# Attention of a fused block: values and sums of a step in one visit, four exponential buffers, step tables for the units

**Profile.** The page is one execution under the profiler, slowest core; times in us unless marked ns, Lnnn a source line. Parts: engine busy times, 40 slices in busy tenths (PEclk is TensorE's granted clock), DMA queues, the critical chain, the costliest instruction groups (busy, mean ns, idle before and its releaser), DMA issues. The chain is left out here.

```text
span 2037.2 us, 27228 instructions
## 1 busy us (share of the span) xinstructions
PE 1717.7 (84%) x9045; PEld 986.8 (48%) x9045; DVE 1200.2 (59%) x3270; ACT 667.0 (33%) x1376; POOL 419.0 (21%) x352
## 2 busy tenths in 40 slices
PE   4299999778999978899998878999982598889894
PEld 0276444657644456674445657444561243344441
DVE  2556887755678775577877656687777322222221
ACT  2313555122245521425552141455320122222221
POOL 2000111610001243000114300011343223333332
PEclk9698999989899998999999889899996798899997
DMA  8776312327731221763322167333214698889882
GB/s 352 277 201 178 64 74 69 111 90 215 198 72 74 69 99 66 216 191 84 106 69 88 48 201 204 84 76 109 88 47 140 184 261 239 246 234 268 238 209 40
DMA packets 105410, 299.60 MB, mean 147 GB/s; under 512 B 23590, under 2 KB 24242, under 8 KB 99222
## 3 DMA queue, kind: packets, MB, share of 16 engines
q1 hardware_dynamic: 94012, 271.17, 43.7%
q0 software_dynamic: 11264, 26.75, 6.5%
HBM read 221.85 MB, written 75.47 MB: 146 GB/s over the span
## 5 line engine op out<-in xcount | busy, mean ns | idle before, releaser
L1123 DVE CUSTOM_DVE_ANT_0 pD<-pD,mask 128x512 f32<-128x512 f32 (+3 forms) x512 | 284.5, 577 | 85.8 <-PE pD L1435 82.4
L846 ACT ACTIVATE p_buf<-pA 128x512 f32<-128x512 f32 (+3 forms) x512 | 242.4, 498 | 226.2 <-PE pA L1455 138.3
L729 POOL TENSOR_TENSOR od<-od,tmp 128x512 f32<-128x512 f32 x32 | 41.1, 1283 | 902.8 <-DVE tmp L1154 902.8
L1353 DVE SCALAR_TENSOR_TENSOR ye<-pC,gath,gbs 96x512 f32<-96x512 f32 x64 | 47.8, 747 | 275.1 <-DMA out<-ye,idu 261.1
L1610 PE MATMUL pA<-weg,gt 128*96 128x384 f32 x512 | 200.2, 540 | 0.9 <-ACT gt L877 0.6
L1451 PE MATMUL pA<-q_stk,k_stk 97*128 97x512 f32 (+3 forms) x512 | 199.1, 413 | 1.6 <-ACT p_buf L846 1.6
L1435 PE MATMUL pD<-k_stk,q_stk 97*128 97x512 f32 (+3 forms) x512 | 189.7, 391 | 2.1 <-DVE mx L1123 1.8
L1123 DVE CUSTOM_DVE_ANT_0 pB<-pB,mask 128x512 f32<-128x512 f32 (+3 forms) x256 | 149.3, 583 | 49.9 <-PE pB L1435 48.3
L1469 PE MATMUL pC<-p_buf,v_rows 128*32 128x512 f32 (+3 forms) x1536 | 166.7, 506 | 2.0 <-ACT od L481 2.0
L1469 PE MATMUL pC<-p_buf,ones 128*32 128x512 f32 (+3 forms) x1536 | 164.6, 501 | 0.0
L846 ACT ACTIVATE p_buf<-pB 128x512 f32<-128x512 f32 (+3 forms) x256 | 124.3, 485 | 100.7 <-PE pB L1455 96.9
(11 more groups left out here) (223 smaller groups left out, 2988.7 us busy)
## 6 DMA issues: line engine op xcount, KB each, us to landing
weg<-in_w_gu SPq DMA_DIRECT2D x64, 768.0 KB, 7.6
q_stk<-scr_qk SPq DMA_DIRECT2D x48, 512.0 KB
k_stk<-scr_qk SPq DMA_DIRECT2D x48, 512.0 KB
wed<-in_w_dn SPq DMA_DIRECT2D x64, 384.0 KB, 5.5
scr_qk<-hi_s SPq DMA_DIRECT2D x64, 256.0 KB, 2.1
scr_qk<-lo_s SPq DMA_DIRECT2D x64, 256.0 KB, 2.3
x_rows<-in_x SPq DMA_DIRECT2D x10, 1024.0 KB, 7.6
wq<-scr_w SPq DMA_DIRECT2D x10, 1024.0 KB, 6.3
```

Of the source, the lines that this page charges most:

```text
L729: pool.tensor_tensor(od[:, 0, :], od[:, 0, :], tmp[:, 1, :], ALU.mult).then_inc(s["an"], 1)
L846: act.activation(p_buf[:, st % 2, j, q0:CH], score_bank[v % 3][:, q0:CH], ACT.Exp).then_inc(s["ex"], 1)
L1123: dve.tensor_tensor_reduce(unit_bank[n % 3][:, 0:w], unit_bank[n % 3][:, 0:w], mask[:, x0:x0 + w], 1.0, -3e38, ALU.add, ALU.max, mx[:, j, ...
L1353: dve.scalar_tensor_tensor(out=ye[r % NY][:, :], in0=pC[0:CAP, r % 2, :], scalar=gath[r % NW][:, bass.ds(e + D, 1)], in1=gbs[r % 2][:, :], ...
```

**Starting point.**

| what | us |
|---|---|
| median of 3 runs | 2045.96 |
| lowest and highest run | 2039.44, 2047.79 |
| profiled execution, its own time | 2038.92 |
| its span in the trace | 2037.2 |
| TensorE busy | 1717.7 (84%) |
| VectorE busy | 1200.2 (59%) |
| ScalarE busy | 667.0 (33%) |
| GpSimd busy | 419.0 (21%) |

**Computes.**

```python
scores = jnp.einsum('bqhd,bkhd->bhqk', Q, K)
causal = jnp.tril(jnp.ones((S, S), bool))
scores = jnp.where(causal[None, None], scores, -jnp.inf)
attn = jax.nn.softmax(scores.astype(jnp.float32), axis=-1).astype(X.dtype)
out = jnp.einsum('bhqk,bkhd->bqhd', attn, V).reshape(B, S, D)
return out @ Wo.T + bo
```

**Modification.** The step tables say after which score how many units stand, at which place of a step its one visit stands, and how many steps after their exponentials the values and the sums of a step are taken. There are four exponential buffers instead of two; to make room, rows for the output projection and the second norm are loaded later. Values and sums are signalled and copied out apart. VectorE makes 1/sum in three operations instead of four, and takes the maxima of units that need no mask by a plain reduction. GpSimd computes the high part of the outputs itself. In the expert stage one semaphore counts both weights of a buffer.

```diff
-AHEAD = 1.3
-EARLY = 1
-PARTS = (0.2, 0.4, 0.8)
-SHARE = share_units()
-TURN = min(NS - 1, 1 + max(n for n in range(NS) if SHARE[n]))
+UNITS_AFTER = ((1, 1, 2, 1), (0, 1, 1, 0), (2, 0, 1, 2), (2, 0, 1, 0),
+               (1, 1, 2, 0), (3, 1, 2, 1), (0, 2, 2, 1), (0, 3, 1, 2),
+               (0, 2, 0, 2), (0, 2, 1, 0), (1, 2, 1, 0), (0, 0, 0, 0))
+VISIT_AT = (7, 7, 4, 1, 6, 3, 5, 4, 2, 6, 7, 1)
+VALUES_LATER = (2, 1, 2, 1, 1, 2, 2, 1, 2, 2, 2)
+SUMS_LATER = (2, 2, 3, 1, 2, 2, 2, 3, 3, 3, 2, 1)
+TURN = 10
+SUM0_AFTER = (20, 29, 33)
+SUM1_AFTER = (3, 4, 5)
+ROUNDS_AFTER = (32, 35)
+NPB = 4
...
-        p_buf = at("p_buf", 144 * KiB, [P, 2, GH, CH])
+        p_buf = [at(f"p_buf{n}", (144, 188, 152, 172)[n] * KiB, [P, GH, CH]) for n in range(NPB)]
...
-            act.activation(od[:, :, :], pC[:, :, :], ACT.Copy).then_inc(s["od"], 1)
+            act.activation(od[:, 0, :], pC[:, 0, :], ACT.Copy).then_inc(s["odv"], 1)
...
+            act.activation(od[:, 1, :], pC[:, 1, :], ACT.Copy).then_inc(s["ods"], 1)
...
-                        for n, dst in ((2, ga), (4, cb1), (3, sbm), (5, gb)):
-                            sp.dma_start(dst[:, :], mod[n].partition_broadcast(P)).then_inc(s["mod"], 16)
-                        sp.dma_start(gabo[:, :], bo.partition_broadcast(P)).then_inc(s["mod"], 16)
+                        sp.dma_start(gb[:, :], mod[5].partition_broadcast(P)).then_inc(s["mod"], 16)
...
                 need(sp, "st", GH * NS * 2)
+                sp.dma_start(ga[:, :], mod[2].partition_broadcast(P)).then_inc(s["mga"], 16)
+                sp.dma_start(gabo[:, :], bo.partition_broadcast(P)).then_inc(s["mga"], 16)
...
+                need(sp, "vv", NG * NS - 2)
+                need(sp, "sm", NG * NS - 2)
+                for n, dst in ((4, cb1), (3, sbm)):
+                    sp.dma_start(dst[:, :], mod[n].partition_broadcast(P)).then_inc(s["mod"], 16)
...
+                def norm_out(g, c):
...
+                    hi = h_hi[:, g, c * CH:(c + 1) * CH]
+                    pool.tensor_tensor(hi, od[:, 0, :], tmp[:, 1, :], ALU.mult).then_inc(s["ah"], 1)
+                    need(pool, "ah", n + 1)
+                    pool.tensor_tensor(od[:, 0, :], od[:, 0, :], tmp[:, 1, :], ALU.mult).then_inc(s["an"], 1)
+                    need(pool, "an", n + 1)
+                    pool.tensor_tensor(h_lo[:, g, c * CH:(c + 1) * CH], od[:, 0, :], hi.bitcast(F32),
+                                       ALU.subtract).then_inc(s["at"], 1)
...
+                    if kc * CH + w <= i * P:
+                        dve.tensor_reduce(mx[:, j, i, kc:kc + 1], unit_bank[n % 3][:, 0:w], AX_X, ALU.max).then_inc(s["df"], 1)
+                        return
...
-                    elif step == 2:
-                        ins = dve.tensor_copy(blk, rcol[:, :].unsqueeze(2).to_broadcast([P, 16, 32]))
                     else:
-                        ins = dve.transpose(tmp[:, 1, :], tmp[:, 0, :])
+                        ins = dve.transpose(tmp[:, 1, :].rearrange("p (b r) -> p b r", r=32),
+                                            rcol[:, :].unsqueeze(2).to_broadcast([P, 16, 32]))
...
-                def out_high(g, c):
-                    need(dve, "an", g * NC + c + 1)
-                    dve.tensor_copy(h_hi[:, g, c * CH:(c + 1) * CH], od[:, 0, :]).then_inc(s["ah"], 1)
...
+                def visit(g, st):
+                    for a in range(NS):
+                        if a + SUMS_LATER[a] == st:
+                            add_up(g, a)
+                        if g and a + SUMS_LATER[a] == st + NS:
+                            add_up(g - 1, a)
+                    for a in range(NS - 1):
+                        if a + VALUES_LATER[a] == st:
+                            weigh(g, a)
+
                 for g in range(NG):
-                        if g + st == 0:
-                            more_units(1)
-                        score(g, st, 0)
-                        more_units(PARTS[0])
-                        score(g, st, 1)
-                        score(g, st, 2)
-                        more_units(PARTS[1])
-                        if st:
-                            weigh(g, st - 1, 0)
-                        score(g, st, 3)
-                        more_units(PARTS[2])
+                        for place in range(8):
+                            if place == VISIT_AT[st]:
+                                visit(g, st)
+                            if place % 2 == 0:
+                                score(g, st, place // 2)
+                            elif g + 1 < NG:
+                                for _ in range(UNITS_AFTER[st][place // 2]):
+                                    unit(g + 1, done)
+                                    done += 1
                         if st == TURN and g + 1 < NG:
-                            more_units(1)
                             turn_max(g + 1)
-                        if st:
-                            weigh(g, st - 1, 1)
-                        more_units(1)
-                    weigh(g, NS - 1, 0)
-                    weigh(g, NS - 1, 1)
+                    for a in range(NS):
+                        if a + (VALUES_LATER + (1,))[a] >= NS:
+                            weigh(g, a)
+                for a in range(NS):
+                    if a + SUMS_LATER[a] >= NS:
+                        add_up(NG - 1, a)
```

More of the change, by code:

```diff
@@ L109 @@
     "ex": "their exponentials",
-    "pv": "values and sums of a step accumulated",
-    "od": "outputs and sums of a chunk in SBUF",
+    "vv": "values of a step accumulated",
+    "sm": "sums of a step accumulated",
+    "odv": "outputs of a chunk in SBUF",
+    "ods": "its sums in SBUF",
     "rch": "steps towards 1/sum",
@@ L140 @@
     "x1": "x, second half, loaded",
-    "mod": "modulation rows loaded",
+    "mod": "modulation rows loaded: cb, sb, gb",
+    "mga": "those of ga and bo",
     "wv": "value weights loaded",
@@ L217 @@
     "ez": "zero rows of the down products",
-    "we0": "gate/up weights of an expert loaded, by buffer",
+    "we0": "weights of an expert loaded, by buffer",
     "we1": "",
@@ L318, in build @@
         h2b = at("h2b", 176 * KiB, [P, 2, 512])
-        ga = at("ga", 188 * KiB, [P, D])
-        gabo = at("gabo", 190 * KiB, [P, D])
+        ga = at("ga", STK0 + 60 * KiB, [P, D])
+        gabo = at("gabo", STK0 + 62 * KiB, [P, D])
         cb1 = at("cb1", 192 * KiB, [P, D])
@@ L430, in build @@
         s_xi, s_hw, s_pw = [s["xi0"], s["xi1"]], [s["hw0"], s["hw1"]], [s[f"pw{n}"] for n in range(4)]
-        s_we, s_wd, s_ga = ([s[f"{x}{n}"] for n in range(NW)] for x in ("we", "wd", "ga"))
+        s_we, s_ga = ([s[f"{x}{n}"] for n in range(NW)] for x in ("we", "ga"))
         s_wst, s_wwr = [s["wst0"], s["wst1"]], [s["wwr0"], s["wwr1"]]
@@ L472, in load_down, with evac_values @@
                 sp.wait_ge(s["dne"], e - (NW - 1))
-            sp.dma_start(wed[r][0:FH, :, :], w_dn[bass.ds(e, 1)].rearrange("o p k f -> (o p) k f")).then_inc(s_wd[r], 16)
-        def evac_chunk(act, g, c):
-            need(act, "pv", g * NS + (4 if c == 0 else NS))
+            sp.dma_start(wed[r][0:FH, :, :], w_dn[bass.ds(e, 1)].rearrange("o p k f -> (o p) k f")).then_inc(s_we[r], 16)
+        def evac_values(act, g, c):
+            need(act, "vv", g * NS + (4 if c == 0 else NS))
             n = g * NC + c
@@ L480, in evac_chunk, with evac_sums @@
                 need(act, "at", n)
-            act.activation(od[:, :, :], pC[:, :, :], ACT.Copy).then_inc(s["od"], 1)
+            act.activation(od[:, 0, :], pC[:, 0, :], ACT.Copy).then_inc(s["odv"], 1)
+        def evac_sums(act, g, c):
+            need(act, "sm", g * NS + (4 if c == 0 else NS))
+            n = g * NC + c
+            if n >= 1:
+                need(act, "rch", 3 * n - 2)
+            act.activation(od[:, 1, :], pC[:, 1, :], ACT.Copy).then_inc(s["ods"], 1)
         block = ctx.enter_context(nc.Block())
@@ L715, in tile_x @@
                     pool.tensor_tensor(od[:, (i + 1) % 2, :], x_in[:, i % 2, :], gabo[:, :], ALU.add).then_inc(s["xg"], 1)
-                for n in range(NG * NC):
-                    g, c = n // NC, n % NC
-                    if n == (NG - 1) * NC:
+                def norm_out(g, c):
+                    n = g * NC + c
+                    pool.wait_ge(s["rch"], 3 * n + 3)
+                    need(pool, "odv", n + 1)
+                    hi = h_hi[:, g, c * CH:(c + 1) * CH]
[5 more added lines that the diff above has]
+                                       ALU.subtract).then_inc(s["at"], 1)
+                for g in range(NG):
+                    if g:
+                        norm_out(g - 1, 1)
+                    if g == NG - 1:
                         need(pool, "var", NT)
                         pool.tensor_tensor(rstd[:, :], var[:, :], nhalf[:, :], ALU.pow).then_inc(s["rs"], 1)
-                        need(pool, "mod", 16 * 5)
+                        need(pool, "mga", 32)
```

(70 more changed lines are left out.)

22 lines of the change are left out of this document (7 added, 15 removed).

**Estimate beforehand.** The prediction took TensorE, busy for 43.84 of 44 us, to set the attention stage's end. Its terms, 46 - 8 - 5 + 7 = 40 us less, gave 2006 us, range 1984 to 2032.

**Outcome.** Run time went down by 2.4%.

The kernel after takes 1995.76 us as the median of four runs (1994.11 to 2000.21), the kernel before 2046.88 us: ratio 0.976, 95% interval 0.973 to 0.979, about 51 us less. The profiled execution after took 2000.21 us for itself, its span is 1998.5 us. TensorE is busy for 1668.1 us (1717.7 before), VectorE for 1154.3 us (1200.2), ScalarE for 665.7 (667.0), GpSimd for 460.6 (419.0).

The account below looks back on a forecast made before the run.

Parts of the forecast that it names:

- main step: Attention: some 23 visits per group become 13; 10 to 11 fewer in 16 groups at 0.27 us each take off 46 us.
- The first group of a batch: Start of each batch's attention: six units no longer run beside the shift row's load, about 2 us per batch, 8 in all.
- The strongest way to the other side: Attention: longer visits starve ScalarE and VectorE, TensorE waits over 3 us per group, ending near 2060 us; chance of slower 0.07.
- GpSimd's third operation: Attention: about 1.3 us more per chunk on GpSimd, off the path but for a batch's last chunk; no term in the sum.
- The loads: Query/key stage: moving four broadcast loads out of this busy stage may give back 7 us.
- Units waiting on VectorE: Attention: VectorE must follow a shorter group but loses some work; 5 us allowed for units waiting on it.

**Why the prediction was right in its outcome, and what it missed.**

**The main cause.** The forecast was 2006 us (1984 to 2032), 40 us less; measured were 1995.76 us, 51 less. Its main step was that TensorE sets the attention's end and pays some 0.27 us for each time it enters and leaves a run of 32-column products (a visit). That is what the runs show. With visits halved from 22 to 11 per group (the forecast counted 23 and 13), the middle groups of a batch went from 44.82 to 41.70 us, 0.28 us per visit. With the values' visit put apart from the sums' again (18 visits, the later ones a place or two earlier) and nothing else changed, the new kernel took 2027.6 us instead of 1995.8 and its middle groups 43.9 us, 0.31 us per visit. The traces show this price in three pieces: a visit starts some 0.1 us late behind a score (0.33 us instead of 0.23), the first score behind it another 0.1 us late (1.00 us instead of 0.89), and the matmul behind that one again (0.34 us instead of 0.23).

The eight middle groups gave 24.9 us. The first group of a batch gave only 1.9 us (with the shorter wait ahead of its first score) and the last 0.8, so that the attention as a whole gave 35 us, where the forecast's sum had 33 (46 - 8 - 5). That these two are so close is partly luck. The sum gives every group 2.9 us, and the first one 2.0 us less. With the three sums (some 1.3 us) counted back, which each group now leaves to the next one, the middle groups gave 3.1 us each, the last 2.1 and the first 0.5; why the last gave less was not tried.

The Trainium skill, "TensorEngine Tiling (Array Packing)", section "Key Properties", says that a change of tiling mode drains TensorE, while a change of tile within a mode does not. By that rule the trace agrees: full-width scores start 1.00 us behind a lone visit's start, but values follow sums, 32 columns wide both, after 0.89 us.

**Fewer visits alone do not give it.** The forecast's sum takes 46 us off for the visits and gives the step tables and the four buffers no price. Yet joining the two visits in the old kernel, with nothing else changed, made it slower: 2070.8 us, middle groups 46.4 us instead of 44.8, with 12 visits. Its visits did become shorter (17.1 us per middle group instead of 18.5), but the rest of TensorE's stream grew from 26.3 to 29.2 us. The new kernel with the old share of units over the steps took 2094.7 us, and with two buffers and every visit one step behind its exponentials 2059.8 us. In all three TensorE stops for VectorE at units that come faster than VectorE empties their banks: a unit of 512 columns costs TensorE 0.23 us and VectorE 0.58 to 0.65 us from one start to the next, and three banks hold the difference. So here a joined visit saved 0.28 us only with single units spread between the scores, and only together with the four buffers, the later products and the places of the visits; which of these three is needed was not told apart.

**The strongest way to the other side was real.** The forecast feared that longer visits would leave VectorE and ScalarE short, so that TensorE waits over 3 us per group, and the time ends near 2060 us. The change avoids it, since its middle groups have TensorE busy for 41.02 of 41.60 us. But the three kernels just named end at 2060 to 2095 us. In a middle group TensorE is idle for 3.5 us with the old share of units, 1.9 us with the visits joined in the old kernel and 2.2 us with two buffers, and the waits that the traces mark there are mostly for VectorE (3.0 to 3.2, 0.8 and 1.7 us), less for ScalarE (0, 0.4 and 0.4 us). The granted clock added to it: with the old share of units, after TensorE had been busy for 0.74 of 1.5 us, it fell to 0.50, the lower of its two levels (1.2 of 2.4 GHz), and 512 columns of a visit took 1.71 us instead of 0.89. Over one such middle group of 50 us the mean granted clock was 0.93, over one of the new kernel 1.00.

**The first group of a batch: 8 us, but from two causes.** The forecast charged 8 us because units no longer run while the shift row is loaded. With five units put ahead of the first score, the stretch between the turned maxima of the first two groups fell from 44.7 to 42.7 us, 8 us in four batches, and the one run took 1987.1 us. The four batches gained 2.5, 1.1, 1.2 and 3.1 us, and the clock tells them apart. These windows of the new kernel begin at the first group of a batch (length, busy time of TensorE, its weight loads, VectorE, ScalarE and GpSimd, granted clock, DMA share, GB/s):

```profile
884.00:886.80 2.80, 0.20 (x2) 0.06 (x1) 0.28 (x1) 0.00 (x0) 0.00 (x0) 0.74 0.64 228
885.40:898.90 13.50, 12.13 (x41) 6.42 (x45) 6.25 (x13) 5.08 (x10) 0.00 (x0) 0.50 0.97 218
898.00:902.00 4.00, 4.00 (x33) 1.71 (x29) 0.96 (x2) 0.90 (x3) 0.00 (x0) 0.88 0.69 154
```

The same place with the five units put ahead, in the second batch:

```profile
882.40:895.90 13.50, 13.22 (x50) 6.20 (x50) 5.50 (x13) 5.04 (x10) 0.00 (x0) 0.50 0.98 213
```

And in the kernel before, where units run ahead of the first score:

```profile
911.50:915.40 3.90, 3.70 (x7) 2.01 (x8) 2.97 (x11) 0.00 (x0) 0.00 (x0) 0.51 0.70 182
```

In the new kernel TensorE does nearly nothing for 2.8 us, and the clock is at 0.50 until about 899. But filling that time does not keep the clock up: in the kernel before it stood at 0.51 while TensorE was busy for 3.70 of 3.90 us. It stayed low for 13.7 us in all four batches of the new kernel, for 10.2 us in three batches of the old one and for 13.7 in the other. With the five units put ahead it was low for 13.7 us in the second and third batch and for 10.2 us in the first and last. In the two batches where it was low for 13.7 us, as in the new kernel, the units gave 1.1 to 1.2 us; the other 3 us or so of the 8 came in the two batches with the shorter stretch, and one run cannot say that the units made it shorter. So the forecast's size was met in part by luck. Units ahead of the first score are a gain that the new kernel does not take.

**The step that missed: GpSimd's third operation, put at nothing.** The forecast took GpSimd's rounding of the outputs as an added operation of 1.3 us, off the path but for the last chunk of a batch, and put nothing for it into the sum. It gave time, in that very chunk, and most of what the change gave beyond the forecast. The start of the projection before, on VectorE and GpSimd:

```profile
723.40 0.71 DVE L1148 STREAM_TRANSPOSE tmp<-od 128x512 f32<-128x512 f32 x1 [1.90 <-ACT od L481]
...
724.19 1.29 POOL L715 TENSOR_TENSOR od<-x_in,gabo 128x512 f32<-128x512 f32 x1 [13.31 <-DVE tmp L1148]
...
724.43 1.33 DVE L1152 COPY tmp<-rcol 128x512 f32<-128x512 f32 x1
...
726.59 1.29 POOL L729 TENSOR_TENSOR od<-od,tmp 128x512 f32<-128x512 f32 x1 [1.11 <-DVE tmp L1154]
...
727.91 0.43 DVE L1159 CAST h_hi<-od 128x512 fp32r<-128x512 f32 x1 [1.40 <-POOL od L729]
...
728.25 0.68 DVE L1237 TENSOR_TENSOR tmp<-pA,ga 128x512 f32<-128x512 f32 x1
```

and after:

```profile
700.30 0.71 DVE L1172 STREAM_TRANSPOSE tmp<-od 128x512 f32<-128x512 f32 x1 [2.15 <-ACT od L477]
...
701.34 0.71 DVE L1176 STREAM_TRANSPOSE tmp<-rcol 128x512 f32<-128x512 f32 x1
...
702.34 1.29 POOL L723 TENSOR_TENSOR h_hi<-od,tmp 128x512 fp32r<-128x512 f32 x1
...
702.59 0.69 DVE L1254 TENSOR_TENSOR tmp<-pA,ga 128x512 f32<-128x512 f32 x1 [0.54 <-PE pA L1408]
```

Before, VectorE could start on the first projected tile (728.25) only when it had waited for GpSimd's product and had rounded it, 4.85 us after it turned the sums; after, that takes 2.29 us, because VectorE waits for nothing of GpSimd's there. With the rounding put back on VectorE the stretch from the first projection product to the first turned rows took 14.1 us instead of 12.55 (14.64 in the old kernel). In all the stretch gave 8.4 us that the forecast did not have: 6.2 of them by the run with the rounding put back. The other 2.2 us may come from the copy that VectorE no longer makes and from the sums copied out apart from the outputs; these were not tried by themselves.

That copy was slow in this chunk. It began on VectorE at 724.43, while an operation of GpSimd's ran from 724.19 to 725.48, and took 1.33 us; its median is 0.42. The Trainium skill, "SBUF — State Buffer", section "SBUF: two separate sides", has it that a VectorE operation in a two-port mode (an fp32 copy within SBUF is named as one) and a GpSimd operation share a port pair as an exclusive lock: the one that starts first holds it for its whole instruction, and the other waits. By that rule the trace agrees: the copy ended at 725.76, 0.28 us after GpSimd's operation. The new kernel has no such copy.

**The loads: right in kind, smaller.** For four broadcast loads moved out of the query/key stage the forecast had 7 us, without rows behind it. The stage became 1.6 us shorter in three batches, 4.8 us. With the four loads put back as traffic alone it took 88.1 us instead of 86.7, against 88.3 in the old kernel; over all traces the means are 86.4 to 86.8 us without these loads in the stage (six traces) and 88.1 to 88.4 with them (three). The first batch gained nothing: its maxima were turned at 180.61 us before and 180.63 after.

**Units waiting on VectorE: 5 us allowed, about right.** The waits of TensorE for VectorE that the traces mark are 0.6 us in each middle group of the new kernel against 0.2 in the old one, and 0.3 us in each first group against none: 4.6 us more in all. What VectorE's plain reduction and its shorter way to 1/sum saved was not tried by itself.

**What to carry to other kernels.**

Count how often TensorE's stream changes between full-width and 32-column products, and price one change from the distances between starts in the trace; but price the joined stretch together with what must now be spread around it: here the joining gained 3.1 us per group with the units spread, and lost 1.6 us without. When a small wait of TensorE appears in a tight stage, look at the granted clock behind it before sizing the loss: with the units in rows, the clock and the idle time cost some 3.5 us each in a group of 50. An operation moved from one helper engine to another is priced where the chunk's result is awaited, not by its own duration.

**What was not expected of the hardware.**

Waits of a quarter to three quarters of a microsecond at a few units in a row were followed by a granted clock of 0.50 and by visits of 1.71 us per 512 columns, nearly twice their usual 0.89. With the old share of units this helped a group to grow from 41.7 to over 50 us with the same matmuls; in the old kernel with joined visits, where the marked waits for VectorE were 0.8 us per group, the clock stayed at 1.00. And the stretch of the routed experts took 440 to 456 us over nine traces, 440.0 and 452.8 us with the same expert code; what sets it was not tried.
